# A tanh forecast that feeds the first parts of two passes in an RK4 recurrence

## What was changed

The copy of the tanh just taken is no longer made in the loop. The tanh of a forecast is kept in `tanh_hat` for two stages, and its copies are the first parts of two passes in a row: the forecast made behind stage 0 fills the passes of stages 2 and 3, that made behind stage 2 fills those of stages 0 and 1 of the next step. Each stage makes its two copies behind the square. Ahead of the loop the first part of the pass of stage 1 is filled from the tanh of the starting q.

```diff
+        start_hat = sem("start_hat")
...
-            def first_part_from_forecast(parity, factor, forecasts, made):
-
+            def forecast_tanh(factor, forecasts, made):
+
+                act.wait_ge(parts_ready[NCH - 1], act.snap(made * PARTS))
                 act.wait_ge(forecast_ready, forecasts)
                 nc.scalar.activation(tanh_hat[:, :], forecast[:, :], ACT.Tanh, scale=unit_of[factor])\
                   .then_inc(hat_ready, 1)
+
+            def first_part_from_forecast(parity, forecasts, made):
+
                 act.wait_ge(hat_ready, forecasts)
 
                 act.wait_ge(parts_ready[NCH - 1], act.snap(made * PARTS))
...
+            nc.scalar.activation(tanh_hat[:, :], q_st[0][:, :], ACT.Tanh, scale=unit_of[1.0]).then_inc(start_hat, 1)
+            act.wait_ge(start_hat, 1)
+            act.wait_ge(start_done, 1)
+            act.wait_ge(parts_ready[NCH - 1], PARTS)
+            for j in range(NCH):
+                nc.scalar.activation(tanh_part(1, j, FIRST), by_block(tanh_hat, CHUNKS[j]), ACT.Copy,
+                                     scale=TANH_SCALE).then_inc(parts_ready[j], 1)
+
...
                     for j in range(NCH):
                         tanh(q, j, made)
-                        if following % 2 == 1:
-                            first_part_as_now(parity, j, made)
                     if following == 0:
                         act.wait_ge(side_ready, now)
                     nc.scalar.activation(square[:, :], q_st[following][:, :], ACT.Square, scale=unit_of[1.0]).then_inc(square_ready, 1)
                     if following % 2 == 1:
-                        first_part_from_forecast(1 - parity, 2.0 if following == 1 else 1.5, act.snap(made >> 1), made)
+                        forecast_tanh(2.0 if following == 1 else 1.5, act.snap(made >> 1), made)
+
+                    first_part_from_forecast(1 - parity, act.snap(made >> 1), made)
```

## The program it belongs to

```python
def _derivative(q, p, drive, coupling, bias):
    i_couple = jnp.tanh(q) @ coupling.T          # 8 x 1024 by 1024 x 1024
    dq = q - q ** 3 / 3.0 - p + drive + i_couple + bias
    dp = EPSILON * (q + ALPHA - BETA * p)
    return (dq, dp)

def _rk4_step(q, p, drive, coupling, bias):
    dq1, dp1 = _derivative(q, p, drive, coupling, bias)
    dq2, dp2 = _derivative(q + 0.5 * DT * dq1, p + 0.5 * DT * dp1, drive, coupling, bias)
    dq3, dp3 = _derivative(q + 0.5 * DT * dq2, p + 0.5 * DT * dp2, drive, coupling, bias)
    dq4, dp4 = _derivative(q + DT * dq3, p + DT * dp3, drive, coupling, bias)
    # q, p advance by DT / 6 * (d1 + 2 * d2 + 2 * d3 + d4) and are clipped to +-20
```

## The kernel as it stood

| | |
|---|---|
| time, median of 3 runs | 5587.29 us (5585.02 to 5588.27) |
| the profiled execution's own time | 5586.82 us |
| its span in the profile | 5585.0 us |
| TensorE busy | 4553.0 us (82%) |
| VectorE busy | 5229.5 us (94%) |
| ScalarE busy | 2682.4 us (48%) |
| chain that ended last: TensorE / VectorE / ScalarE | 53% / 35% / 3% |
| mean granted clock of TensorE | 0.994 |

### Its profile

One profiled execution on the slowest core, in us unless ns is written; L12 is line 12 of the kernel. 1 busy time (PEld: TensorE's weight loads), 2 busy tenths in 40 slices (PEclk: granted clock), 3 DMA queues, 4 the chain that ended last, 5 costly groups with the idle time before them and its releaser, 6 DMA issues.

```text
span 5585.0 us, 848594 instructions
## 1 busy us (share of the span) xinstructions
PE 4553.0 (82%) x394763; PEld 4139.7 (74%) x394763; DVE 5229.5 (94%) x33104; ACT 2682.4 (48%) x12552; POOL 5.7 (0%) x16
## 2 busy tenths in 40 slices
PE   7887888888888888888888888888888888888887
PEld 3447777777777777777777777777777777777777
DVE  5568999999999999999999999999999999999999
ACT  3334444444444444444444444444444444444444
POOL 0000000000000000000000000000000000000000
PEclk9999999999999999999999999999999999999999
DMA  5100000000000000000000000000000000000000
GB/s 224 48 16 1 0 8 0 8 0 0 8 0 8 0 8 0 7 0 0 8 0 8 0 8 0 0 8 0 8 0 8 0 0 8 0 8 0 8 0 8
DMA packets 11599, 57.09 MB, mean 10 GB/s; under 512 B 2616, under 2 KB 2616, under 8 KB 8512
## 3 DMA queue, kind: packets, MB, share of 16 engines
q1 hardware_dynamic: 11056, 55.84, 2.5%
q10 hardware_dynamic: 528, 1.05, 0.1%
HBM read 40.11 MB, written 16.78 MB: 10 GB/s over the span
## 4 chain that ended last, share of the span: by engine, by line
PE 53%; DVE 35%; issue 7%; ACT 3%; DMA 1%; DVEq 0%; SPq 0%; ACTq 0%
PE ps L642 48%; DVE xb L683 17%; DVE tanh_parts L683 7%; DVE xb L843 5%; ACT xb L452 3%; DVE xb L862 3%; PE ps L531 2%; DVE drive L683 1%; DVE xb L955 1%; PE ps L586 1%; PE ps L549 1%; PE ps L565 1%; PE ps L575 1%; DMA xb<-in_x 0%; DVEq L1074 0%
## 5 line engine op out<-in xcount | busy, mean ns | idle before, releaser
L642 PE MATMUL ps<-coup,tanh_parts 128*16 128x96 f16 (+1 forms) x393408 | 4206.4, 202 | 955.2 <-DVE tanh_parts L683 942.7
L642 PEld LDWEIGHTS ps<-coup,tanh_parts 128*16 128x16 f16 x393408 | 3979.2, 90 | 1183.1 <-DVE tanh_parts L683 1169.1
L683 DVE SCALAR_TENSOR_TENSOR xb<-xb 128x64 f32<-128x64 f32 (+2 forms) x17412 | 2949.0, 211 | 17.7
L452 ACT ACTIVATE xb<-xb 128x24 f32<-128x24 f32 (+1 forms) x4098 | 941.5, 230 | 2385.0 <-DVE xb L683 2341.8
L843 DVE STREAM_TRANSPOSE xb<-ps 128x96 f32<-128x96 f32 (+1 forms) x6144 | 1620.6, 270 | 106.6 <-PE ps L642 8.8
L683 DVE SCALAR_TENSOR_TENSOR tanh_parts<-xb,tanh_parts 128x24 f16<-128x24 f32 (+1 forms) x4098 | 709.1, 173 | 16.5
L501 ACT ACTIVATE xb<-xb 128x64 f32<-128x64 f32 x2048 | 500.5, 244 | 64.1
L458 ACT ACTIVATE tanh_parts<-xb 128x24 f16<-128x24 f32 (+1 forms) x2050 | 470.6, 230 | 64.6
L862 DVE SCALAR_TENSOR_TENSOR xb<-xb 128x64 f32<-128x64 f32 x2049 | 456.5, 223 | 37.8 <-issue 1.1
L470 ACT ACTIVATE tanh_parts<-xb 128x24 f16<-128x24 f32 (+1 forms) x2048 | 356.7, 221 | 121.0
L464 ACT ACTIVATE xb<-xb 128x64 f32<-128x64 f32 x1024 | 262.2, 256 | 0.8
(11 more groups left out here) (69 smaller groups left out, 712.8 us busy)
## 6 DMA issues: line engine op xcount, KB each, us to landing
xb<-in_x SPq DMA_DIRECT2D x8, 2048.0 KB, 7.8
drive<-in_x_pt SPq DMA_DIRECT2D x8, 2048.0 KB, 25.0
out_pt<-drive SPq DMA_DIRECT2D x16, 1024.0 KB, 5.4
drive<-in_coupling_t SPq DMA_DIRECT2D x8, 512.0 KB, 12.0
mask_v<-in_cond SPq DMA_DIRECT2D x8, 132.0 KB
probs<-in_wo ACTq DMA_DIRECT2D x1, 1024.0 KB, 5.6
w_qkv<-in_wq SPq DMA_DIRECT2D x1, 64.0 KB, 3.8
w_qkv<-in_wk SPq DMA_DIRECT2D x1, 64.0 KB, 5.3
```

Of the source, the lines that this page charges most:

```text
L452: nc.scalar.activation(cols(tanh_sb, CHUNKS[j]), cols(q, CHUNKS[j]), ACT.Tanh, scale=unit_of[1.0])\
L642: last = nc.tensor.matmul(product(s, o)[SQ * g:SQ * g + ROWS, :], tanh_parts[:, s % 2, k, :], coup[:, k, part, g, n0:n1, :].rearrange("p c ...
L683: return V.scalar_tensor_tensor(out=out, in0=a, scalar=factor, in1=c, op0=ALU.mult, op1=op1)
```

## Forecast, written ahead of the run

The prediction took a loop closing once a stage as the bound: TensorE's pass (2.10 us), a transpose, VectorE's rest, the next pass. An earlier square saves 512 x 0.02 = 10 us: 5587 - 10 = 5577 us, range 5560 to 5592.

## Measured

About level: a run takes 0.36% less time than it did.

| | before | after |
|---|---|---|
| time, median | 5586.16 us (6 runs, 5584.6 to 5589.2) | 5566.44 us (6 runs, 5564.71 to 5568.61) |
| ratio, 95% interval | 1 | 0.9964 [0.9951, 0.9977] |
| span of the profiled execution | 5585.0 us | 5565.6 us |
| TensorE / VectorE / ScalarE busy | 4553.0 / 5229.5 / 2682.4 us | 4536.3 / 5207.3 / 2530.4 us |
| chain that ended last: TensorE / VectorE / ScalarE | 53% / 35% / 3% | 54% / 36% / 2% |

The kernel is 0.36% faster, 19.7 us, or 39 ns for each of 512 steps.

A forecast was written before the change was run, and what follows sets the result against it.

The forecast's parts named there:

- those copies do not hold TensorE: TensorE's pass: claimed it waits for VectorE's rest, written last, not for ScalarE's copies, so moving them frees no time there.
- The step on the square: Stage leading to stage 3: without the second piece's copy the square ends earlier, the cubic starts 0.02 to 0.03 us sooner.
- more than that cannot come back: Stage with the cubic: its 2.52 us is only 0.02 us above the TensorE-bound 2.50 us before; 10 us in all.
- The way to slower: ScalarE behind stage 0: new waits push a tanh back 0.25 us, 51 us lost, 5638 us; slower by over 0.2%: 0.07.

## Afterwards

### Why the time fell by twice what was forecast

The kernel took 5566.4 us instead of 5586.2 us, 0.36% less. 5577 us were forecast, with a range of 5560 to 5592 us, a chance of 0.38 for faster by over 0.2% and of 0.55 for within 0.2%. The direction and one of two causes were right. The gain came to twice the forecast, since the other cause had been ruled out, so that 5566.4 us lies in the range in part by luck: the range was wide enough to hold a gain that the forecast gave a reason against.

The main cause is that two chains ran side by side and the change shortened both. TensorE's pass of a stage starts when VectorE has written the rest of tanh's first piece, and its second chunk starts when both the rest and the first part of the second piece are there; in stages 1 and 3 that first part was ScalarE's copy, and it came last. A step took 10042 ns before and 9999 ns after. Stages 1 and 3 are 20 ns shorter each, since the second chunk no longer waits for the copy; stage 0 is 12 ns shorter, since the square comes sooner and with it the tanh; and stage 2 is 19 ns longer in every second step.

- **The step "those copies do not hold TensorE" failed.** It looked at the start of the pass, where the rest is indeed last. The second chunk was released by the copy: over some 500 steps the copy ended 850 ns behind the start of the first piece's rest, the second piece's rest at 829 ns (stage 1) and 817 ns (stage 3), and the weight load that opens the second chunk came at 901 and 900 ns. After the change it comes at 880 and 870 ns, and the stages take 2495 and 2493 ns instead of 2514. That is 40 ns a step, 20 us, were nothing else in the way. The whole-pass line of the chain hides such a hold: it shows as 2.12 us instead of 2.10 (2060 and 2040 ns in the means).
- **The step on the square was right, and its size nearly so.** It said that without the copy the square ends sooner, and that the cubic of stage 3 then starts 20 to 30 ns sooner, for 10 us in all. Before, that cubic started 33 ns behind the end of the square; after, it starts 24 ns sooner, and the tanh ahead of stage 0's pass comes 13 ns sooner against the rest that waits for it. That this rest waits for the tanh is read from its end: it lies 216 ns behind the tanh's, before and after. With only the square moved ahead of the copy the kernel took 5579.2 us against 5587.4 us, 8 us less: stage 0 was 19 ns shorter, stages 1 and 3 were 4 to 5 ns longer, since the copy came later still.
- **The bound on it, "more than that cannot come back", failed.** It compared stage 3 (2.52 us) with stage 2 (2.50 us) and took the 0.02 us between them for all that could be had. Stages 0, 1 and 3 took 2512 to 2514 ns, 18 to 20 ns above what an undisturbed stage takes (2494 ns), so three stages had something to give.
- **Neither chain alone brings the whole.** With the copies put back as work that nothing reads, so that the square is late but TensorE is not held, the kernel took 5582.6 us against 5587.4: stage 3 kept its 20 ns and stage 0 lost as much to the late tanh. (The ratio's interval, 0.9983 to 1.0002, holds 1; it is the stage means that show this.) With the change in stage 3's pass alone it took 5572.2 us, in stage 1's alone 5582.5 us, each against 5587.4. Stage 3's half is worth three times stage 1's: it shortens stage 3 by 20 ns and stage 0 by 12, while stage 1's half gains 17 ns in stage 1 and loses 10 ns a step behind a jump of VectorE's loop.
- **Part of the gain was given back at VectorE's loop.** Every second step its sequencer jumps back ahead of the cubic of stage 1, and the cubic comes 0.23 us later than without. Before, the held second chunk of stage 1 covered some 20 ns of that; with it gone, stage 2 behind a jump takes 2528 ns instead of 2510. (Of the six kernels in which only ScalarE's copies and square differ, the three in which the copy holds stage 1 show 2504 to 2510 ns, the three in which it does not 2528 to 2530.) With the cubic ahead of the jump and one sum moved into an idle gap it takes 2493 ns, and the kernel 5557.0 us against 5587.0 (ratio 0.9946 [0.9933, 0.9960]): 9 us below the changed kernel. The two ratios' intervals overlap, but all five runs (at most 5558.5 us) lie below all six of the changed kernel (at least 5564.7 us), and a step is 17 ns shorter in the means.
- **The way to slower did not come about.** It was a first-piece tanh behind stage 0 made late by ScalarE's copies and shares. After the change ScalarE waits for VectorE ahead of that tanh (0.19 us in a step without a jump, 0.30 us in one with a jump).

In the version with the cubic ahead of the jump stage 0 still takes 2501 ns where the others take 2493 to 2495. There too its rest ends 216 ns behind the tanh and takes 148 ns instead of 141, so the tanh still comes some 7 ns late. With only the square moved on the kernel before, where stage 3 was some 25 ns longer, the rest ended 234 ns behind the tanh and stage 0 took 2494 ns. What in VectorE's chain of stage 3 would have to go for both to be short is open; no run tried it.

### What to carry to other kernels

Where a pass is released in two chunks, find for each chunk what comes last: a line that shows the whole pass as one piece of the chain does not say that nothing waited inside it. Where two chains end within 20 ns of each other, a change that shortens one of them brings only part of the gain (here some 5 and 8 of 20 us), and half-changes are a better test of the sum than the whole one. After a gain, look at the next place that the old wait had covered, here the jump of a loop.

### What the runs showed of the hardware

A late operand can show in a VectorE operation's duration and not as idle time: the rest of stage 0's first piece took 141 ns where its tanh was early (the kernel before with the square ahead of the copy), 160 ns before the change, and 182 ns in the changed kernel with the square late, and TensorE's first matmul of the pass came 196, 215 and 237 ns behind its start. In the last two its end lay 216 and 215 ns behind the end of the tanh, in the first 234 ns. Such a group has hardly any idle time in the page (16.0 us over 4098 operations after), so its mean duration has to be read by stage. Perfetto Trace Analysis, a page of the Trainium skill, says in its section "DVE / Act Engine Instruction" that a VectorE record starts when the operation executes, behind its semaphore wait; these durations do not agree with that, and the measurement decides.

A jump of VectorE's loop costs more than its own record. Here the branch takes 0.06 us in the trace, and the next operation starts 367 ns behind the one before it, where it is 136 ns without a jump. The Trainium skill's page Advanced Engine Details and Errata gives some 108 ns for a compare-and-branch (section "Control Flow Timing"); neither the 0.06 us nor the 0.23 us of delay here agrees with it.

Back-to-back ScalarE copies overlap, the second of a pair starting 0.13 us behind the first though each takes 0.22 us: the 4096 first-part copies after kept ScalarE busy for 714.5 us, while before, 2050 copies that each waited for their tanh took 470.6 us and the other 2048, made in pairs, 356.7 us. That difference, 113 us, is most of the 152 us by which ScalarE's busy time fell; the kernel's own time fell by 20 us, for the reasons above.
